# A slot-to-token table in place of the dispatch: indirect loads and stores move into the slot experts

## The edit

`build_dispatch` is gone, and with it xs and ys. `build_slots` also makes the inverse table: for every slot the token that holds it. For each of 8 pieces of 16 token tiles, VectorE makes one-hot matrices of the slot's line (128 wide) and column (136 wide, times the token's number), and TensorE sums their products in one PSUM tile; the weights and all of x3 (`base`) are loaded to SBUF beside it. In `build_slot_experts` GpSimd gathers each tile's rows of h3 and scatters its results to `picked`, in the order of tokens; VectorE copies the row numbers of both, and adds the pass-through part to `base`. `build_combine` reads `picked` densely. The zeroing now covers `picked`.

```diff
 build_slots:
+                for piece in range(PICKS * PIECES_OF_PICK):      # tensor
+                    pe.wait_ge(hot_ready, at(piece + 1))
+                    for n in range(HOT):
+                        mm = pe.matmul(holder_ps[:, :], line_hot[piece % 2][:, n, :], column_hot[piece % 2][:, n, :],
+                                       start=(piece == 0 and n == 0), stop=(piece == PICKS * PIECES_OF_PICK - 1 and n == HOT - 1))
+                    mm.then_inc(hot_used, 1)
...
+                for piece in range(PICKS * PIECES_OF_PICK):      # vector
+                    k, tiles = piece // PIECES_OF_PICK, piece % PIECES_OF_PICK * HOT
+                    if piece >= 2:
+                        vec.wait_ge(hot_used, at(piece - 1))
+                    vec.tensor_tensor(line_hot[piece % 2][:, :, :], slot_tiles[:, 0:P].unsqueeze(1).broadcast_to([P, HOT, P]),
+                                      spread(line[:, k, tiles:tiles + HOT], P), ALU.is_equal).then_inc(hot_made, 1)
+                    for n in range(HOT):
+                        vec.tensor_scalar(column_hot[piece % 2][:, n, :], slot_tiles[:, :], column[:, k, tiles + n:tiles + n + 1],
+                                          numbered[:, k, tiles + n:tiles + n + 1], ALU.is_equal, ALU.mult).then_inc(hot_made, 1)
+                    vec.wait_ge(hot_made, at((piece + 1) * (HOT + 1)))
+                    vec.sem_inc(hot_ready, 1)
...
-def build_dispatch(nc, d, route):
...
 build_slot_experts:
+                def gather(tile, i):                             # gpsimd
+                    pool.wait_ge(take_ready, at(tile + 1))
+                    pool.sem_inc(began, 1)
+                    pool.indirect_dma_start(xs[i % (2 * AHEAD)][:, :], None, d["h3"], bass.IndirectOffsetOnAxis(ap=take[i % (2 * AHEAD)][:, :], axis=0),
+                                            bounds_check=TOKENS - 1, oob_is_err=False).then_inc(xs_in[i % (2 * AHEAD)], 16)
+
+                def scatter(tile, i):
+                    pool.wait_ge(y_ready, at(tile + 1))
+                    pool.sem_inc(began, 1)
+                    pool.indirect_dma_start(d["picked"], bass.IndirectOffsetOnAxis(ap=give[i][:, :], axis=0), y[i][:, :], None,
+                                            bounds_check=PICKS * TOKENS - 1, oob_is_err=False).then_inc(y_out[i], 16)
+
+                def round_of(r, gathers):
...
+                        scatter(tile, i)
+                        if i < gathers:
+                            gather(tile + EARLY, i + EARLY)
...
-                def take_y(tile, i, r):
+                def take_y(tile, i, r, first):                   # vector
                     vec.wait_ge(down_done, at(tile + 1))
...
+                    vec.sem_inc(passed, 1)
+                    vec.tensor_copy(give[i][:, :], give_row[:, bass.ds(tile, 1)]).then_inc(y_ready_part, 1)
+                    vec.tensor_copy(y[i][:, :], y_ps[i % 2][:, 0:DIM]).then_inc(y_ready_part, 1)
+                    vec.wait_ge(y_ready_part, at(2 * tile + 2))
+                    vec.sem_inc(y_ready, 1)
+
+                def number_rows(tile, i):
...
+                    vec.tensor_copy(take[i % (2 * AHEAD)][:, :], take_row[:, bass.ds(tile, 1)]).then_inc(take_ready, 1)
+
+                def round_of(r, numbers, weights, half=None, b=None, twos=None, first=False):
                     for i in range(2 * AHEAD):
                         tile = r * (2 * AHEAD) + i
+                        take_y(tile, i, r, first)
+                        if i < weights:
                             take_weights(tile + 3, i + 3)
+                        if i < numbers:
+                            number_rows(tile + EARLY, i + EARLY)
+                        if half is not None and i < PASSED:      # PASSED is 2
...
+                            vec.scalar_tensor_tensor(h[half][:, i, :], h[half][:, i, :], pass_w[:, bass.ds(r * PASSED + i, 1)], gb[b][:, :],
+                                                     ALU.mult, ALU.mult).then_inc(h_weighed, 1)
+                        if half is not None and i == PASSED:
...
+                            vec.tensor_tensor(base[:, bass.ds(r * PASSED, PASSED), :], base[:, bass.ds(r * PASSED, PASSED), :], h[half][:, :, :], ALU.add).then_inc(h_added, 1)
...
 build_combine, for each of 16 steps:
+                    for k in range(PICKS):                       # sync
+                        sync.dma_start(y[k][step % DEPTH][:, :, :], step_rows(d["picked"], k * ALL_STEPS + step)).then_inc(y_in[k][step % DEPTH], 16)
...
+                    for j in range(NT):                          # scalar; NT is 4
+                        ins = act.activation(y[0][i][:, j, :], y[0][i][:, j, :], ACT.Copy, scale=shares[:, 0, step * NT + j:step * NT + j + 1])
...
+                    for j in range(NT):                          # vector: mix, scale, add
+                        vec.scalar_tensor_tensor(y[1][i][:, j, :], y[1][i][:, j, :], shares[:, 1, step * NT + j:step * NT + j + 1], y[0][i][:, j, :],
+                                                 ALU.mult, ALU.add).then_inc(mixed, 1)
...
+                    vec.tensor_tensor(y[1][i][:, :, :], y[1][i][:, :, :], gb[step // STEPS_PER_BATCH][:, :].unsqueeze(1).broadcast_to([P, NT, DIM]), ALU.mult).then_inc(scaled, 1)
...
+                    vec.tensor_tensor(base[:, tiles, :], base[:, tiles, :], y[1][i][:, :, :], ALU.add).then_inc(x_ready, 1)
...
-                            pool.indirect_dma_start(y[i][:, k * NT + j, :], None, d["ys"], bass.IndirectOffsetOnAxis(ap=to[i][k * NT + j][:, :], axis=0),
-                                                    bounds_check=SLOTS - 1, oob_is_err=False).then_inc(fetched[i], 16)
```

More of the change, by code:

```diff
@@ L2259, in _ @@
                 act.wait_ge(zeros_ready, at(1))
-                for n in range(SLOT_TILES // ZERO_TILES):
-                    rows = d["xs"][n * ZERO_TILES * P:(n + 1) * ZERO_TILES * P, :]
+                for n in range(PICKS * TILES // ZERO_TILES):
+                    rows = d["picked"][n * ZERO_TILES * P:(n + 1) * ZERO_TILES * P, :]
                     act.dma_start(rows.rearrange("(p t) f -> p (t f)", p=P), zeros[:, :]).then_inc(zeroed, 16)
@@ L2447, in build_slots @@
     E = FFN_EXPERTS
-    logits, shares, pass_w, slots, tile_expert = (route[n] for n in ("logits", "shares", "pass_w", "slots", "tile_expert"))
+    HOT = 16
+    PIECES_OF_PICK = TILES // HOT
+    ROUND = 1.5 * 2 ** 23
+    W1 = HALVES * DFF
+    logits, shares, pass_w, tile_expert, weights, base = (route[n] for n in ("logits", "shares", "pass_w", "tile_expert", "weights", "base"))
+    take_row, give_row = route["take_row"], route["give_row"]
     with ExitStack() as ctx:
@@ L2473, in build_slots @@
         has = sb("has", [P, PICKS, TILES])
+        numbered = sb("numbered", [P, PICKS, TILES])
+        column = sb("column", [P, PICKS, TILES])
+        line = sb("line", [P, PICKS, TILES])
+        line_hot = [sb(f"line_hot{i}", [P, HOT, P]) for i in range(2)]
+        column_hot = [sb(f"column_hot{i}", [P, HOT, SLOT_TILES]) for i in range(2)]
+        holder = sb("holder", [P, SLOT_TILES])
+        empty = sb("empty", [P, SLOT_TILES])
+        row_of = sb("row_of", [P, SLOT_TILES])
         passed_ends = sb("passed_ends", [P, SLOT_TILES, E - 1])
@@ L2586, in _ @@
                 seq.wait()
-                seq.done(vec.tensor_copy(slots[:, :, :], slot_f[:, :, :]))
+                seq.done(vec.tensor_scalar(column[:, :, :], slot_f[:, :, :], 1.0 / P, (P - 1) / (2.0 * P), ALU.mult, ALU.subtract))
+                seq.wait()
+                seq.done(vec.tensor_scalar(column[:, :, :], column[:, :, :], ROUND, None, ALU.add))
+                seq.wait()
+                seq.done(vec.tensor_scalar(column[:, :, :], column[:, :, :], ROUND, None, ALU.subtract))
+                seq.wait()
+                seq.done(vec.scalar_tensor_tensor(line[:, :, :], column[:, :, :], -float(P), slot_f[:, :, :], ALU.mult, ALU.add))
+                seq.wait()
+                for piece in range(PICKS * PIECES_OF_PICK):
[9 more added lines that the diff above has]
+                    vec.sem_inc(hot_ready, 1)
                 seq.done(vec.tensor_tensor(passed_ends[:, :, :], spread(slot_tiles[:, :], E - 1), ends[:, 0:E - 1].unsqueeze(1).broadcast_to([P, SLOT_TILES, E - 1]), ALU.is_ge))
@@ new lines, in _ @@
+                vec.wait_ge(hot_used, at(PICKS * PIECES_OF_PICK))
+                seq.done(vec.tensor_copy(holder[:, :], holder_ps[:, :]))
+                seq.wait()
+                seq.done(vec.tensor_scalar(empty[:, :], holder[:, :], 0.0, NO_SLOT, ALU.is_equal, ALU.mult))
+                seq.done(vec.tensor_scalar(row_of[:, :], holder[:, :], TOKENS + 0.5, float(TOKENS), ALU.is_gt, ALU.mult))
+                seq.wait()
+                seq.done(vec.scalar_tensor_tensor(give_row[:, :], holder[:, :], -1.0, empty[:, :], ALU.add, ALU.add))
@@ L2654, in build_slot_experts @@
+                seq.done(vec.tensor_scalar(holder[:, :], holder[:, :], -1.0, 0.0, ALU.add, ALU.max))
```

(145 more changed lines are left out.)

90 lines of the change are left out of this document (34 added, 56 removed).

## The computation

```python
logits = jnp.einsum('btd,ed->bte', x, gate_w) + expert_bias   # 12 experts: 8 FFN, 4 pass-through
topk_logits, topk_idx = jax.lax.top_k(logits, 2)
topk_w = jax.nn.softmax(topk_logits, axis=-1)
...
h = jax.nn.silu(jnp.einsum('btd,efd->btef', x, w1))           # 256 -> 512
y = jnp.einsum('btef,edf->bted', h, w2)                       # 512 -> 256
out = jnp.einsum('bte,bted->btd', w_ffn, y) + w_zero[..., None] * x
# and around it:  x = x + gb * out(h)
```

## The kernel as it stood

| | |
|---|---|
| time, median of 3 runs | 3714.3 us (3708.72 to 3723.21) |
| the profiled execution: its own time, span of its trace | 3720.33 us, 3718.6 us |
| busy: PE, DVE, ACT, POOL | 68%, 55%, 35%, 22% |
| mean granted TensorE clock over the span | 0.747 |
| DMA traffic | 534.50 MB, mean 144 GB/s |

### Profiler output for the unedited kernel

One profiled execution on the slowest core, in us unless ns is written; L12 is line 12 of the kernel. 1 busy time (PEld: TensorE's weight loads), 2 busy tenths in 40 slices (PEclk: granted clock), 3 DMA queues, 4 the chain that ended last, 5 costly groups with the idle time before them and its releaser, 6 DMA issues. The chain is left out here.

```text
span 3718.6 us, 108270 instructions
## 1 busy us (share of the span) xinstructions
PE 2512.0 (68%) x42132; PEld 1852.5 (50%) x42132; DVE 2027.9 (55%) x5459; ACT 1311.2 (35%) x3125; POOL 812.3 (22%) x1185
## 2 busy tenths in 40 slices
PE   5988983478888576556762777777840059999800
PEld 2555653455555365423441555555530059999800
DVE  2387888556666354571042777777762024444476
ACT  3766763356666344240000434333420012222200
POOL 0222321135555411000000101111104620000076
PEclk8998995555555576777756988888965579999955
DMA  3457878734444455408947111111114322222275
GB/s 107 161 188 271 299 279 286 268 97 102 102 103 103 132 183 189 147 31 333 393 165 296 45 60 60 60 60 60 58 35 168 108 68 70 71 71 71 69 222 164
DMA packets 381201, 534.50 MB, mean 144 GB/s; under 512 B 122140, under 2 KB 299256, under 8 KB 375288
## 3 DMA queue, kind: packets, MB, share of 16 engines
q1 hardware_dynamic: 294488, 327.10, 26.9%
q0 software_dynamic: 66240, 169.20, 13.8%
q10 hardware_dynamic: 20320, 36.44, 2.7%
HBM read 327.58 MB, written 216.15 MB: 146 GB/s over the span
## 5 line engine op out<-in xcount | busy, mean ns | idle before, releaser
L1106 ACT ACTIVATE ss_write_ps<-ss_state,ss_gammas 128x64 f32<-128x64 f32 x1024 | 263.3, 303 | 197.4 <-DVE ss_state L1154 197.4
L2728 PE MATMUL se_up_ps<-se_xT,se_w 128*128 128x128 f32 x2176 | 267.4, 276 | 0.1
L477 PE MATMUL dc_rows_ps<-dc_weights,dc_hT 128*128 128x512 f32 x512 | 258.3, 628 | 5.7 <-ACT dc_rows L606 4.5
L2866 POOL DMA_INDIRECT cb_y<-scratch_ys,cb_to x128 | 137.1, 1071 | 565.4 <-DVE cb_to L2880 526.7
L2736 PE MATMUL se_y_ps<-se_w,se_aT 128*128 128x256 f32 x1088 | 257.2, 379 | 0.0
L2728 PEld LDWEIGHTS se_up_ps<-se_xT,se_w 128*128 128x128 f32 x2176 | 255.9, 193 | 0.6 <-DVE se_w L2793 0.5
L2793 DVE COPY se_w<-mx_weights 128x2048 f32 x136 | 166.7, 1227 | 101.3 <-issue 101.3
L2736 PEld LDWEIGHTS se_y_ps<-se_w,se_aT 128*128 128x128 f32 x1088 | 196.4, 190 | 21.1
L1071 PE MATMUL ss_write_ps<-ss_solved,ss_k_rows 16*64 16x64 f32 x4096 | 180.6, 322 | 38.9 <-DVE ss_solved L1149 38.6
L1154 DVE TENSOR_TENSOR ss_state<-ss_write_ps,ss_block_mask 128x128 f32<-128x128 f32 x512 | 129.7, 292 | 134.5 <-PE ss_write_ps L1071 134.5
L2718 PE MATMUL se_xt_ps<-se_ident,se_xs 128*128 128x128 f32 x272 | 52.5, 276 | 220.3 <-DMA se_xs<-scratch_xs 220.3
(11 more groups left out here) (352 smaller groups left out, 5737.3 us busy)
## 6 DMA issues: line engine op xcount, KB each, us to landing
ex_w<-in_w_all SPq DMA_DIRECT2D x64, 1024.0 KB, 21.1
scratch_rows<-dc_rows POOLq DMA_DIRECT2D x64, 512.0 KB, 6.2
scratch_vw<-dc_out POOLq DMA_DIRECT2D x64, 512.0 KB, 6.0
dc_c_rows<-scratch_rows SPq DMA_DIRECT2D x64, 384.0 KB, 5.8
scratch_xs<-wa_zeros ACTq DMA_DIRECT2D x34, 512.0 KB, 14.4
se_xs<-scratch_xs SPq DMA_DIRECT2D x136, 128.0 KB, 2.0
scratch_ys<-se_y SPq DMA_DIRECT2D x136, 128.0 KB, 1.7
ss_wq_rows<-scratch_vw SPq DMA_DIRECT2D x128, 128.0 KB, 2.3
```

The source lines that it names most:

```text
L477: mm = pe.matmul(to, hT[i][:, k, :], weights[:, k, columns], start=(k == 0), stop=(k == HALVES - 1), skip_group_check=True)
L1106: ins = act.activation(write_ps[b][:, k, 0:WIDTH], state[b][:, k, :], ACT.Copy, scale=gammas[i][:, b, k, c:c + 1])
L2728: mm = pe.matmul(up_ps[i % 2][:, c * P:(c + 1) * P], w[i % (2 * AHEAD)][:, k * DFF + c * P:k * DFF + (c + 1) * P], xT[i % 2][:, k, :], sta ...
L2866: pool.indirect_dma_start(y[i][:, k * NT + j, :], None, d["ys"], bass.IndirectOffsetOnAxis(ap=to[i][k * NT + j][:, :], axis=0), bounds_che ...
```

## Expected

It took TensorE's 3.72 us a tile to bound the slot experts and traffic to bound combine. From 3714 us it took 203 (dispatch) and 100 (combine), added 52 (slots) and 14 (experts): 3477 us, range 3430 to 3550.

## On the chip

New time over old: 0.9396, so faster.

The changed kernel takes 3488.39 us (median of 4 runs, 3483.75 to 3495.82) against 3714.09 us before (4 runs). The ratio is 0.9396, with a 95% interval of 0.9382 to 0.941: 226 us faster. The profiled execution took 3495.82 us, its trace spans 3493.6 us.

What follows compares the result with a forecast made beforehand.

Steps and rivals of the forecast that it cites:

- The dispatch, with its start and end, goes: 203 us: Ahead of the slot experts: removing the row-moving stage with 128 indirect stores was to save about 203 us.
- The experts' first gather and last store cost 6 us: At the start and end of the slot experts: 6 us added for the first gather and last store.
- The one-hot table and its small steps cost 52 us in slots: In slots: eight pieces at 5.6 us, 45 us in all, plus 7 for small steps and TensorE's last products.
- Combine falls from 189 us to 89: Last stage: without indirect DMA, 25 MB take 82 us, 89 with first load and last store; 100 us saved.
- the 306 worked out from the old stage's share: Combine's traffic: the old stage's 193 GB/s at DMA share 0.63 gives some 306 GB/s at full share.
- VectorE's 70 us: In combine: 4.3 us of VectorE work a step with gaps, 70 us for 16 steps.
- GpSimd's two issues a tile fit under 3.72 us: In the slot experts: GpSimd's two indirect DMAs a tile take about 2.6 us with gaps, under TensorE's 3.72.
- VectorE's tile comes close under 3.72 us, and costs 8 us of overlap: In the slot experts: VectorE perhaps 3.2 us a tile with waits and address arithmetic; 8 us added for lost overlap.
- If VectorE's tile gets too long, TensorE's clock falls to 0.50 and the kernel ends near 3950 us: Slot experts, strongest way to slower: VectorE passes 3.72 us and TensorE starves; slower by over 0.5% given 0.05.
- Its 500 us: Slot experts at half clock: up to 3.7 us more a tile, some 500 us over 136 tiles.

## Afterwards

### Why the prediction was right in its sum, and which terms were off

The main cause of the 226 us: GpSimd no longer issues 256 indirect transfers, one every 1.3 us or so, in two stages that it held up. It issues 272 of them beside the slot experts, where TensorE was busy 100% at the full clock and stays so: from the first down product to the last y the stage took 503.8 us before and 504.0 us after. Two runs show what the issues cost. With only the dispatch's 128 indirect stores left out, the old kernel took 3581.95 us in place of 3716.82, 135 us less. With only combine's 128 indirect loads made dense, it took 3665.51 us, 51 us less. These 186 us are the greater part of the 295.6 us that the two stretches gave back; the rest came with loads and VectorE work that are gone or moved, and the stage that numbers the slots took back 71.9 us.

The prediction was 3477 us, and 3488.39 was measured, in its range of 3430 to 3550. That the sum came out only 11 us off is in part luck: three terms were together 34 us too favourable, two others 21 us too pessimistic, and the part before slots was 1.5 us shorter in the trace after. Point by point:

- *The dispatch, with its start and end, goes: 203 us.* Right. From the end of slots to the experts' first load it was 200.3 us, of which the 2.2 us between two stages stay: 198 us came back.
- *The experts' first gather and last store cost 6 us.* Too small, about 15. From the experts' first load to the first down product it was 10.1 us and is 19.4, since the copies of the row numbers wait 7.7 us for the gate rows' load and the gathers come behind them. From the last y to combine's first load it was 4.3 us and is 10.4: the last scatter is issued there.
- *The one-hot table and its small steps cost 52 us in slots.* This is the term that missed most: slots grew by 71.9 us. The table has 59 us of it, with 6.6 us a piece against 5.6 worked out, as a 136-column comparison took 0.27 us and not 0.2. Nearly all the rest was missed altogether: the weight loads moved into slots stand ahead of ScalarE's exponential in its order of work, and VectorE waited 14.8 us for it. With the exponential put first, the kernel took 3474.34 us, 14 us less.
- *Combine falls from 189 us to 89.* From its first load to the end it fell from 191.1 us to 78.1, so 113 us came back and not 100. The traffic ran at 354 GB/s over the steady part, not at the 306 worked out from the old stage's share. The prediction had the traffic alone above VectorE's 70 us. The traffic does hold the stage: with 19.6 us of VectorE's work left out the kernel took 3487.69 us, the same time. But VectorE stands at the same limit, 64.6 us busy in the 65.8 us of the steady part. The Trainium skill, page "DMA: Bandwidth & Descriptors", section "Where 436 GB/s comes from", puts a core's share of the memory bandwidth at about 358 GB/s; the mean of 354 GB/s is near it, but from 3440 to 3476 us the trace shows 384 GB/s, 7% above it, and the measurement decides.
- *Of combine's gain, how much is the indirect issue?* The prediction did not ask. From the last y to the end, combine took 195 us before and takes 88.5. With dense loads alone the old one still took 143 us, with VectorE busy 129 us in it and 42 MB to move. So some 52 us of the 107 come from the issue alone. The other 55 us come with the rest of the change, which no run takes apart: the residual base kept on chip (25 MB to move), the pass-through product done beside the experts, and one scaling moved to ScalarE.
- *GpSimd's two issues a tile fit under 3.72 us.* Right, but they take more than the 2.6 us that it gave them: GpSimd was busy 332 us in 504, 2.4 us a tile, with gaps about 3.1.
- *VectorE's tile comes close under 3.72 us, and costs 8 us of overlap.* This was wrong in size, and the 8 us did not come. VectorE was busy 2.1 us a tile, and the stage did not grow. One more operation of 1.22 us a tile still cost nothing (3488.71 us); two cost 97 us (3585.05 us). The gaps, which the prediction added to the busy time as waits and address arithmetic, close when there is work to run beside them: ahead of the copy of the weights they fell from 144 to 21 us over the stage.
- *If VectorE's tile gets too long, TensorE's clock falls to 0.50 and the kernel ends near 3950 us.* (Its 500 us on top of 3477 would be 3977.) The first half can be had, the second did not come: with two operations more, TensorE was busy 89% and its granted clock was still 1.00, the upper of its two levels. The tile cost 4.40 us, set by VectorE. Whether longer idle times in this stage would lower the clock wasn't tried.

### What to carry to other kernels

Ask what an indirect transfer costs the engine that issues it, and which stage has that engine idle beside a full TensorE: there 272 issues cost nothing, alone 128 of them cost 135 us. When loads are moved into an earlier stage, look at the engine that issues them: a small operation behind them in its order can hold the chain. When leaving out an engine's work changes nothing, look whether that engine was waiting before: here VectorE and the traffic stood at the same pace. And take an off-path engine's headroom from its busy time first, then check it with a dose of added work.

### What the runs showed of the hardware

- GpSimd's indirect issue is stretched by some of VectorE's operations beside it. In the changed kernel's last tiles, without a copy beside it, the issue of a scatter took 0.98 us. Started within about 0.2 us of the 1.23 us copy of 2048 columns it mostly took 1.38 to 1.58 us. With VectorE work added to each tile it took about 2.0 us: with one addition (two inputs of 1024 columns, both on chip) the addition ran over its start and the copy behind it; with two additions and no copy beside it, it still took 1.92 us. So not the copy alone does it; in the run with one addition an issue with hardly any of this beside it took 1.02 us. In the run with one addition, and then in that with two:

```profile
3201.74 1.23 DVE L2857 TENSOR_TENSOR se_spare<-mx_weights 128x1024 f32<-128x1024 f32 x1
3202.18 2.04 POOL L2726 DMA_INDIRECT se_xs<-scratch_h,se_take  x1 [0.30 <-issue]
...
3202.88 1.22 DVE L2834 COPY se_w<-mx_weights 128x2048 f32 x1
...
3204.53 1.02 POOL L2732 DMA_INDIRECT scratch_picked<-se_y,se_give  x1 [0.31 <-DVE se_take L2851]
```

```profile
3202.55 1.23 DVE L2857 TENSOR_TENSOR se_spare<-mx_weights 128x1024 f32<-128x1024 f32 x1
3202.75 1.92 POOL L2726 DMA_INDIRECT se_xs<-scratch_h,se_take  x1 [0.30 <-DVEq L2844]
...
3203.70 1.22 DVE L2858 TENSOR_TENSOR se_spare<-mx_weights 128x1024 f32<-128x1024 f32 x1
...
3204.83 1.22 DVE L2834 COPY se_w<-mx_weights 128x2048 f32 x1
```

  The Trainium skill, page "SBUF — State Buffer", section "Who interferes with whom", names a port pair that VectorE and GpSimd share and that such a copy can take. By that page whichever starts first holds the pair for its whole instruction. In the changed kernel an issue started 0.20 us ahead of the copy (3203.57 and 3203.77 us): it was still the issue that got longer, 1.55 us, while the copy kept its 1.23.
- VectorE's gap before a copy whose address is computed as the kernel runs closed behind a running operation: 131.6 us of it over the experts became 0.3 us.
- A queue of loads held back the engine that issues them. At 301 GB/s and a DMA share of 0.92, single issues of ScalarE took 4.2 to 4.5 us in place of the first one's 0.4, and its next operation waited behind them.
- TensorE's granted clock was 0.53 on average in slots until the one-hot products began (0.50 is its lower level, 1.2 GHz), 0.69 over their first 8 us, and 1.00, the upper level (2.4 GHz), from 2835 us to the end of slots, where TensorE was busy 26.7 us in 44.5 with pauses of 2.6 us. It stayed 1.00 in the experts with TensorE busy 89%.
